# Depthwise stage: numbering the places of a patch by columns, and storing four neighbouring columns from one partition

### What does this kernel compute?

```python
def _L3_conv_ref(x, A_kernel, B_kernel, gate_A_kernel, gate_B_kernel, W_out, b_out, T):
    ...
    gate_B = jax.nn.sigmoid(ifft_real(gB_f[None] * x_f))      # depthwise convolution, 7 x 7 taps
    b_spatial = ifft_real(B_f[None] * x_f)                    # depthwise convolution, 7 x 7 taps
    ...
    b_t = b_spatial * gate_B
    ...
    log_values = log_z + jnp.log(jax.nn.softplus(h_tilde_seq) + EPS)
    log_h = heinsen_scan_log(log_coeffs, log_values)
    h_final = jnp.exp(log_h[-1])
    return h_final @ W_out + b_out
x = x + _L3_conv_ref(_gn(x), L3_conv_A_kernel, ..., L3_conv_b_out, 8)
```

### Which lines change?

Place `i` of a patch is now column `i // 8`, row `i % 8`. The transposes write their 128 places by field, group of 4 rows and patch, so that a write has runs of 4 elements. `hid` holds 4 rows of a column next to each other, and is written by two half-size VectorE operations instead of one. A projected tile has on each partition one patch and row, and in its four blocks four neighbouring columns. The residual still comes in four transfers, now of 128 partitions each; the tile is stored in one transfer with runs of 2 KB instead of four with runs of 512 B.

```diff
@@ spread_taps
-                    oy, ox = divmod(spot + i, PATCH)
+                    ox, oy = divmod(spot + i, PATCH)
@@ depthwise_layer
-        hid = m.sb("hid", [128, 2, SPOTS, PX])
+        hid = m.sb("hid", [128, 2, SPOTS // 4, PX, 4])
...
-        p_turn = [m.ps(f"p_turn{i}", [128, PATCH, 2 * SPOTS]) for i in range(2)]
+        p_turn = [m.ps(f"p_turn{i}", [128, 2, 2, SPOTS // 4, 4, 4]) for i in range(2)]
+        by_patch = [t[:, :, :, :, :, :].rearrange("p h f s a y -> p h f (s a y)") for t in p_turn]
...
@@ load_residual
                 for d in range(4):
-                    sp.dma_start(xr[d * PX:(d + 1) * PX, w % 4], cells[(1 - x) * SHIFT + d][:, y:y + 4]).then_inc(r_loaded[w % 4], 16)
+                    sp.dma_start(xr[:, w % 4, d], cells[(1 - x) * SHIFT + d][:, y:y + 4]).then_inc(r_loaded[w % 4], 16)
@@ store
                 sp.wait_ge(added, w + 1)
-                for d in range(4):
-                    sp.dma_start(out[0, r * PATCH + y:r * PATCH + y + 4].rearrange("y (a d) c -> d a y c", d=PATCH)[x + d],
-                                 outs[d * PX:(d + 1) * PX, w % 4]).then_inc(stored[w % 4], 16)
+                cells = out[0, r * PATCH + y:r * PATCH + y + 4].rearrange("y (a d) c -> a y d c", d=PATCH)
+                sp.dma_start(cells[:, :, x:x + 4].rearrange("a y d c -> a y (d c)"),
+                             outs[:, w % 4].rearrange("p d c -> p (d c)")).then_inc(stored[w % 4], 16)
@@ turn
-                    mm = pe.transpose(p_turn[u % 2][:, i, :], cells, ident[:, :])
+                    places = p_turn[u % 2][:, i // 4, :, :, i % 4].rearrange("p f s y -> p (f s) y")
+                    mm = pe.transpose(places, cells, ident[:, :])
@@ project
                 for i in range(4):
-                    spot = (y + i) * PATCH + x
-                    mm = pe.matmul(p_out[w % 2][:, i, :], hid[:, r % 2, spot:spot + 4].rearrange("p s a -> p (s a)"),
+                    mm = pe.matmul(p_out[w % 2][:, i, :], hid[:, r % 2, (x + i) * 2 + y].rearrange("p a y -> p (a y)"),
                                    w_plain, start=True, stop=True)
@@ gate_first
-                act.activation(gate[:, u % 2], p_turn[u % 2][:, :, SPOTS:2 * SPOTS], ACT.Exp,
+                act.activation(gate[:, u % 2].rearrange("p (h n) -> p h n", h=2), by_patch[u % 2][:, :, 1], ACT.Exp,
@@ gated
-                dve.scalar_tensor_tensor(out=bt[:, u % 3], in0=p_turn[u % 2][:, :, 0:SPOTS], scalar=f_shift[:, 0:1],
-                                         in1=gate[:, u % 2], op0=ALU.add, op1=ALU.mult).then_inc(bt_made, 1)
+                dve.scalar_tensor_tensor(out=bt[:, u % 3].rearrange("p (h n) -> p h n", h=2), in0=by_patch[u % 2][:, :, 0],
+                                         scalar=f_shift[:, 0:1], in1=gate[:, u % 2].rearrange("p (h n) -> p h n", h=2),
+                                         op0=ALU.add, op1=ALU.mult).then_inc(bt_made, 1)
@@ softplus
-                dve.scalar_tensor_tensor(out=hid[:, r % 2, :, x:x + PATCH].rearrange("p s a -> p a s"), in0=bt[:, u % 3],
-                                         scalar=0.0, in1=soft[:, u % 2], op0=ALU.max, op1=ALU.add).then_inc(hid_made, 1)
+                for half in range(2):
+                    part, at = slice(half * BANK // 2, (half + 1) * BANK // 2), x + half * 4
+                    done = dve.scalar_tensor_tensor(out=hid[:, r % 2, :, at:at + 4].rearrange("p s a y -> p s (a y)"),
+                                                    in0=bt[:, u % 3, part].rearrange("p (s n) -> p s n", n=16), scalar=0.0,
+                                                    in1=soft[:, u % 2, part].rearrange("p (s n) -> p s n", n=16),
+                                                    op0=ALU.max, op1=ALU.add)
+                done.then_inc(hid_made, 1)
```

More of the change, by code:

```diff
@@ L1694, in depthwise_layer @@
         f_shift = m.sb("f_shift", [128, 2])
-        hid = m.sb("hid", [128, 2, SPOTS, PX])
+        hid = m.sb("hid", [128, 2, SPOTS // 4, PX, 4])
         room = m.sb("room", [128, 15, BANK])
-        gate, bt, soft = (room[:, a:z].rearrange("p n (a s) -> p n a s", s=SPOTS) for a, z in ((0, 2), (2, 5), (5, 7)))
+        gate, bt, soft = (room[:, a:z] for a, z in ((0, 2), (2, 5), (5, 7)))
         xr, outs = (room[:, a:z].rearrange("p n (a c) -> p n a c", c=CH) for a, z in ((7, 11), (11, 15)))
         p_conv = [m.ps(f"p_conv{i}", [128, 4, BLOCK_PY * PX]) for i in range(2)]
-        p_turn = [m.ps(f"p_turn{i}", [128, PATCH, 2 * SPOTS]) for i in range(2)]
+        p_turn = [m.ps(f"p_turn{i}", [128, 2, 2, SPOTS // 4, 4, 4]) for i in range(2)]
+        by_patch = [t[:, :, :, :, :, :].rearrange("p h f s a y -> p h f (s a y)") for t in p_turn]
+        og_turn = by_patch[0].rearrange("p h f n -> p (h f n)")[:, 0:2 * CH].rearrange("p (a n) -> p a n", a=2)
         p_out = [m.ps(f"p_out{i}", [128, 4, CH]) for i in range(2)]
@@ L1713, in depthwise_layer @@
         og_final = m.sb("og_final", [KTAPS, CH])
-        og_room = hid[:, :, :, :].rearrange("p r s a -> p (r s a)")
+        og_room = hid[:, :, :, :, :].rearrange("p r s a y -> p (r s a y)")
         og_taken = 0
@@ L1802, in _ @@
                     sp.wait_ge(og_final_ready, 1)
-                    sp.wait_ge(stored[0], 64)
-                    sp.wait_ge(stored[2], 64)
+                    sp.wait_ge(stored[0], 16)
+                    sp.wait_ge(stored[2], 16)
                     store_origin(HALO, 0, SIDE - HALO)
             for s in range(4):
-                sp.wait_ge(stored[s], 64 * (total // 4))
+                sp.wait_ge(stored[s], 16 * (total // 4))
             store_origin(0, ROWS - HALO, HALO)
@@ L1836, in turn @@
                     cells = raw[:, patch, :] if u // units % 2 else raw[:, :, patch]
-                    mm = pe.transpose(p_turn[u % 2][:, i, :], cells, ident[:, :])
+                    places = p_turn[u % 2][:, i // 4, :, :, i % 4].rearrange("p f s y -> p (f s) y")
+                    mm = pe.transpose(places, cells, ident[:, :])
                 mm.then_inc(turned, 1)
             def project(w):
-                r, x, y = w // 4, w // 2 % 2 * 4, w % 2 * 4
+                r, x, y = w // 4, w // 2 % 2 * 4, w % 2
                 pe.wait_ge(hid_made, 4 * r + 4)
@@ L1853, in turn_origin @@
                 for i in range(2):
-                    mm = pe.transpose(p_turn[0][:, i, :], og_xs[:, i, :], ident[:, :])
+                    mm = pe.transpose(og_turn[:, i, :], og_xs[:, i, :], ident[:, :])
                 mm.then_inc(og_turned, 1)
@@ L2036, in residual @@
                 if w >= 4:
-                    dve.wait_ge(stored[w % 4], 64 * (w // 4))
+                    dve.wait_ge(stored[w % 4], 16 * (w // 4))
                 dve.tensor_tensor(outs[:, w % 4], p_out[w % 2][:, :, :], xr[:, w % 4], ALU.add).then_inc(added, 1)
@@ L2051, in origin_window @@
                     chained(dve.tensor_copy(og_win[:, :, first:first + k],
-                                            p_turn[0][:, part, base:base + span * k].rearrange("p (y d) -> p y d", d=k)))
+                                            og_turn[:, part, base:base + span * k].rearrange("p (y d) -> p y d", d=k)))
                 chained(dve.tensor_reduce(og_sum, og_kern[:, 1, :], mybir.AxisListType.X, ALU.add))
```

### What does the profiler show before the change?

One profiled execution on the slowest core, in us unless ns is written; L12 is line 12 of the kernel. 1 busy time (PEld: TensorE's weight loads), 2 busy tenths in 40 slices (PEclk: granted clock), 3 DMA queues, 4 the chain that ended last, 5 costly groups with the idle time before them and its releaser, 6 DMA issues. The chain is left out here.

```text
span 4778.3 us, 107900 instructions
## 1 busy us (share of the span) xinstructions
PE 4404.8 (92%) x36006; PEld 3300.3 (69%) x36006; DVE 3389.0 (71%) x9795; ACT 2866.4 (60%) x6430; POOL 2616.7 (55%) x2043
## 2 busy tenths in 40 slices
PE   6999999999999999777899989999749997999995
PEld 5777777777777777544677766777423446999995
DVE  7888888888888888651566666666427994666766
ACT  0888888888888888412333333333326883666665
POOL 0999999999999999402233322333105661122222
PEclk8999999999999999887899999999879998999997
DMA  7222222222222222497322222222566887999995
GB/s 312 66 74 75 74 75 74 76 73 74 74 75 74 76 73 77 173 383 258 108 72 73 71 86 69 71 73 71 203 229 212 291 292 254 268 287 292 289 290 131
DMA packets 754787, 713.02 MB, mean 149 GB/s; under 512 B 60694, under 2 KB 635413, under 8 KB 745688
## 3 DMA queue, kind: packets, MB, share of 16 engines
q1 hardware_dynamic: 735723, 672.74, 45.7%
q10 hardware_dynamic: 14717, 20.01, 1.2%
q0 software_dynamic: 3808, 13.47, 0.7%
HBM read 506.70 MB, written 199.29 MB: 148 GB/s over the span
## 5 line engine op out<-in xcount | busy, mean ns | idle before, releaser
L309 POOL TENSOR_TENSOR at_bias<-at_tri,at_mask 128x1024 f32<-128x1024 f32 x512 | 1216.9, 2377 | 26.3 <-DMA at_mask<-in_L_conv_mask_bias_dram 10.6
L427 ACT ACTIVATE at_probs<-at_neg_s,at_neg_max 128x256 f32<-128x256 f32 x2048 | 870.9, 505 | 0.7 <-DVE at_neg_max L478 0.7
L478 DVE CUSTOM_DVE_ANT_0 at_neg_s<-at_p_s,at_bias 128x256 f32<-128x256 f32 x2048 | 759.8, 418 | 7.6 <-PE at_p_s L350 2.9
L301 POOL TENSOR_TENSOR at_paired_t<-at_probs_t 128x512 f32<-128x512 f32 x512 | 658.2, 1286 | 9.1 <-ACT at_probs_t L419 4.9
L969 ACT ACTIVATE ml_h<-ml_p_turns,l_b 128x512 f32<-128x512 f32 x384 | 263.8, 687 | 608.9 <-PE ml_p_turns L928 608.9
L361 PE MATMUL at_p_t<-all_ident,at_probs 128*128 128x128 f32 x4096 | 628.2, 276 | 0.6 <-DVE at_probs_t L486 0.4
L361 PEld LDWEIGHTS at_p_t<-all_ident,at_probs 128*128 128x128 f32 x4096 | 476.0, 141 | 131.7 <-issue 104.1
L1070 POOL TENSOR_TENSOR ml_x2t<-ml_z,ml_xb 128x512 f32<-128x512 f32 x128 | 163.9, 1280 | 677.6 <-DVE ml_z L1036 677.6
L937 PEld LDWEIGHTS ml_p<-l_w1s,ml_h 128*128 128x128 f32 x4096 | 471.9, 192 | 52.7 <-issue 52.7
L1997 POOL TENSOR_TENSOR dw_room<-dw_room,all_b_plain 128x512 f32<-128x512 f32 x128 | 178.1, 1392 | 592.1 <-DMA dw_room<-x3t 592.0
L928 PE MATMUL ml_p_turns<-ml_h,l_w 128*128 128x512 f32 x1024 | 487.2, 599 | 2.3 <-DVE ml_h L1002 2.3
(11 more groups left out here) (230 smaller groups left out, 9168.8 us busy)
## 6 DMA issues: line engine op xcount, KB each, us to landing
dw_xw<-planes SPq DMA_DIRECT2D x128, 528.0 KB, 4.7
sp_xs<-x SPq DMA_DIRECT2D x128, 512.0 KB, 9.1
dw_wts<-patch_w SPq DMA_DIRECT2D x128, 512.0 KB, 6.2
planes<-pw_plane SPq DMA_DIRECT2D x128, 264.0 KB, 3.0
in_xs<-in_x_dram SPq DMA_DIRECT2D x32, 1024.0 KB, 7.7
at_xs<-in_x_dram SPq DMA_DIRECT2D x256, 128.0 KB, 2.5
at_kvs<-in_L_conv_kv_x_dram SPq DMA_DIRECT2D x256, 128.0 KB, 2.7
at_mask<-in_L_conv_mask_bias_dram SPq DMA_DIRECT2D x256, 128.0 KB, 3.3
```

Source lines behind the costliest of these rows:

```text
L301: pool.tensor_tensor(paired_t[:, n % 2, part], probs_t[:, n % 3, part, 0], probs_t[:, n % 3, part, 1], ALU.add).then_inc(paired, 1)
L309: pool.tensor_tensor(bias[:, n % 2, part], tri[:, part], mask[:, n % 4].unsqueeze(1).broadcast_to((128, 4, COLS)), ALU.add).then_inc(maske ...
L427: e = act.activation(probs[:, h, qh, :], neg_s[:, n % 2, h, qh, :], ACT.Exp, bias=neg_max[:, n % 2, i:i + 1], scale=-1.0)
L478: t = dve.tensor_tensor_reduce(neg_s[:, n % 2, h, qh, :], p_s[h][:, qh, :], bias[:, n % 2, i, :], -1.0, 3.0e38, ALU.add, ALU.min, neg_max[ ...
```

### What were the times without the change?

| | |
|---|---|
| time, median of 3 runs | 4782.44 us (4778.90 to 4783.41) |
| profiled execution: its time, its span | 4780.51 us, 4778.3 us |
| PE, PEld busy | 4404.8 us (92%), 3300.3 us (69%) |
| DVE, ACT, POOL busy | 3389.0 us (71%), 2866.4 us (60%), 2616.7 us (55%) |
| granted TensorE clock, mean | 0.957 |
| DMA | 713.02 MB, mean 149 GB/s |

### Faster or slower?

The kernel needs nearly the same time, 0.18% less.

| | before | changed |
|---|---|---|
| time, median of 20 runs each | 4782.06 us | 4771.31 us |
| ratio | | 0.9982 (95% interval 0.9974 to 0.9991) |
| profiled execution, its span | 4778.3 us | 4766.5 us |

The change makes the kernel faster by 0.18% (0.09% to 0.26%), 8.6 us by the ratio and 10.8 us by the medians.

A forecast was written before the change was run, and what follows sets the result against it. The prediction took TensorE to set the pace for most of the depthwise stage and SyncE's issues after the last convolution. Sum: 4782.4 - 9 - 8 - 4 = about 4762 us, range 4748 to 4774 us.

The forecast's parts named there:

- about 4 us: At the very end of the kernel: one store issue a tile instead of four takes away about 4 us.
- that SyncE paces the units after the last convolution: After the last convolution: SyncE's eight issues, 3.8 us a tile, set the pace; some 10 tiles save 0.9 us each, 9 us.
- the 3.3 us of ScalarE and VectorE: After the last convolution: tiles that still have activations fall back to the pace of ACT and DVE, about 3.3 us.
- 2.4 us of issues a tile: SyncE's queue after the last convolution: five issues a tile instead of eight, 2.4 us instead of 3.8.
- 8 us less: Last six tiles, which only project and store: each saves up to 1.4 us, 8 us in all.
- TensorE sets the pace where the convolutions run: Most of the depthwise stage: TensorE is busy 100.00 of 100.00 us and does not wait for DMA, so no gain expected.
- The stated way to a slower kernel: Transposes writing PSUM in runs of 4: at 1.53 times the cost they grow by 84 us, about 4845 us; slower: 0.08.
- the 0.9 that had been forecast: VectorE's transposed write after the change: two half-size operations with runs of 16 take about 0.9 us together, off the path.

### Why the forecast had the right sign and twice the gain

**What made the kernel faster: fewer store issues, about half of it at the very end.** With the one-transfer store put alone into the kernel before, the time was 4772.5 us, ratio 0.9982 (0.9973 to 0.9992), the same as with the whole change. From the start of the last residual addition to the end the old kernel took 11.9 us, because SyncE was still working through twenty store issues of 9.69 us: the addition ended at 4767.06 us, and the last store was issued at 4772.2. In the changed kernel it ended at 4759.79, and the last store was issued at 4759.8. In all six profiled kernels that store a tile in one transfer it is 7.3 to 7.4 us. These 4.5 us are the part of the gain that every such run shows. The forecast had "about 4 us" here. The rest of the 8.6 to 10.8 us is not placed as surely. One more part, about 1 us, shows in every such run: from the first matmul of the stage to the first turn after the last convolution it took 681.5 us before and 680.0 to 680.8 in these six, one execution each, where the forecast had nothing.

**The step that failed: that SyncE paces the units after the last convolution.** The forecast read from the last 20 us of the timeline that SyncE, at 3.8 us a tile, is never free, and took the tiles before them, some 10 of them, to be paced by it too, so that they would fall back to the 3.3 us of ScalarE and VectorE and give 9 us. The 15 units of that stretch went from 65.1 to 60.6 us, 4.3 to 4.0 us a unit. Its own figures spoke against it: 4.4 us a tile was read from the trace, and SyncE's issues make 3.8. What the engines waited for was there to be read in the trace of the kernel before, from 4680 us (the first line) and 4684 us to the end; columns are total us, times and longest:

```profile
DVE dw_room L2038 <- DMA out_dram<-dw_room: 10.1, 4, 3.2
SPq L1774 <- DVE dw_room L2038: 8.1, 8, 2.1
```

SyncE can make a unit wait only through the residual addition (L2038), which needs the residual loaded, with the bias added to it, and an earlier tile stored. That addition waited for a transfer four times, and all four lie behind the last turn (at 4754.82, 4758.68, 4762.52 and 4766.37 us); in the 15 units it never did, and there the queue waited for VectorE instead. The pace is a loop over three engines. Here is one round of it in the chain of waits of the changed kernel (start, length, what):

```profile
4714.81 1.13 PE dw_p_out L1849 x8
4715.94 0.89 PE dw_p_turn L1840 x8
4716.85 0.78 ACT dw_room L1910
4717.63 0.52 ACT dw_room L1924
4718.15 0.52 ACT dw_room L1915
4718.66 0.53 ACT dw_room L1928
4719.25 0.31 issue
4719.56 0.42 DVE dw_hid L2035
4719.97 0.67 DVE dw_room L2017
4720.73 1.22 issue
4721.95 0.69 DVE dw_room L2046
4722.78 2.05 PE dw_p_out L1849 x8
```

The projection waits for an addition, the next turn stands behind the projection on TensorE, the activations wait for the turn, and the next addition stands behind the softplus write, the gate product and the magnitude (the 1.22 us of "issue" cover its run, 1.36 us instead of 0.69 as a bias addition of GpSimd ran beside it) on VectorE. One round is 8.0 us and serves two units, since the tiles alternate between two PSUM buffers. No engine is full (VectorE, the busiest, has 30.22 of 40 us), and yet the units come no faster. The chain of the kernel before runs through the same steps. The proof is in moving one thing, in the changed kernel: with the addition put ahead of those three VectorE operations, after the last convolution only, and SyncE's issues left alone, the 15 units took 47.1 us instead of 60.6 and the kernel 4761.4 us. With SyncE relieved instead (the residual in one transfer, two issues a tile and not five) they took 65.4 us, and with the store alone changed in the kernel before 68.8 us, far from the 50 us that 3.3 us a unit would make.

**The term that was mis-sized: 2.4 us of issues a tile, and how many tiles feel it.** It was worked out as five issues of 0.48 us. The new form of the transfers costs 0.60 us an issue, so a tile costs about 3.2 us. And of the six tiles after the last turn only the last three come at SyncE's pace: their additions stood 3.8 to 3.9 us apart before and 3.4 to 3.6 after. Three tiles times 0.4 us make 1.2 us, and the stretch went from 23.8 to 22.9 us, where 8 us less had been forecast. With the residual's loads in the old form their issue was back at 0.43 us, and the stretch 21.3 us.

**What held.** TensorE sets the pace where the convolutions run: it is busy 99.6 to 100 of 100 us before and after, and the lower DMA share there (1.03 to 0.93) went with no more than the 1 us above. The Trainium skill, "Perfetto Trace Analysis", section "DMA Optimizations", recommends larger transfers where a kernel is DMA-bound; by that rule, the trace agrees, since TensorE waited for a transfer once in this stage, 6.0 us before and 6.2 after, and larger stores gave that stretch 1 us of 681. The stated way to a slower kernel, scattered PSUM writes that stretch the transposes, did not happen: 157.7 us before and 156.0 after. VectorE's `hid` write fell from 1.21 to 1.12 us a unit on average. With nothing beside it in the last units it takes 0.76 us against 1.05 before, less than the 0.9 that had been forecast; beside a bias addition of GpSimd it takes up to 1.83 us, and that raises the average.

**What stays open.** Of the 11.8 us between the two profiled executions 4.5 lie in the 15 units. VectorE's write stands once in each round of two units, and is 0.3 us shorter with nothing beside it, which by estimate is about 2 us of them. Whether the change gives them is not shown: with the loads in the old form and everything else as in the changed kernel the units took 66.9 us in the profiled execution, and in three kernels whose SyncE had less to do than in the changed one they took 65 to 69 us at a granted clock of 0.71 to 0.76, against 0.83. In those most additions come in pairs, 2.7 to 2.9 us apart and then 5 to 7.5. What the clock costs there is open too: with six added matmuls a unit it was 1.00 and the units took 60.4 us, but the added matmuls took time of their own. What decides between the pairs and the more even spacing was not found. The order of VectorE's operations was changed only together with the rest of the change, and not in the kernel before. And each kernel was profiled once: with the store alone changed, the profiled execution took 4.8 us more than the median, as much as the difference that is in question.

### What carries over to other kernels?

- A queue that is solid in the last microseconds need not be the pace of the stretch before; look at what the queue itself waits for, and take the spacing of the tiles from the whole stretch.
- Where no engine is full, follow the chain of waits once round until it comes back to the same instruction: the length of the round over the number of units that it serves is the pace. The order of operations on one engine is often what closes the loop; here a change of that order was worth about as much again as the change studied, 4761.4 against 4771.3 us.
- Count issues at the cost of their new form: four stores of 128 partitions and 512 B runs instead of one of 2 KB runs made the kernel 3% slower, as the issuing engine then held back the whole stage (4926.6 us).
- Before calling a gain inside a stage real, compare the profiled execution with the kernel's median: differences of about 4 us in one stretch were no larger than that between one execution and its kernel's median.

### What did the runs show of the hardware that was not expected?

- The time that SyncE's queue spends on one issue hangs on the form of the transfer. Medians in these kernels: 0.43 us for 64 KB to 32 partitions with four runs of 512 B each; 0.60 us for 64 KB to 128 partitions with one run of 512 B, the partitions stepping through memory in two levels (32 by 4); 0.54 to 0.60 us for a store of 256 KB with runs of 2 KB in the same two levels; 0.32 us for a load of 256 KB to 128 partitions with runs of 2 KB at one even step. So neither the bytes nor the number of partitions sets it alone, and the expectation that partitions do did not hold. The loads beside it seem to play a part too: the same store took 0.54 us beside loads of the old form and 0.60 us beside loads of the new one.
- A softplus write of the same 512 elements a partition took 1213 ns on average with single scattered elements and 2 x 558 ns with runs of 16. These averages hold two cases. With nothing beside it in the last 15 units it took 1.03 to 1.06 us before and 0.76 us for both halves after. Beside a bias addition of GpSimd (about 1.27 us at its shortest) it took 1.27 to 2.16 us before and up to 1.83 us after. The magnitude, 0.69 us by itself, took up to 1.76 us in that case. The gate product and the residual addition, which read PSUM, kept their 0.72 to 0.75 us and 0.68 us in both kernels. Lines of the kernel before (a write with nothing beside it, then a bias addition and the write beside it) and of the changed kernel (a write with nothing beside it):

```profile
4717.11 1.05 DVE L2030 SCALAR_TENSOR_TENSOR dw_hid<-dw_room 128x512 f32<-128x512 f32 x1 [2.92 <-ACT dw_room L1926]
...
4728.14 1.26 POOL L1997 TENSOR_TENSOR dw_room<-dw_room,all_b_plain 128x512 f32<-128x512 f32 x1 [2.69 <-DMA dw_room<-x3t]
4728.16 2.16 DVE L2030 SCALAR_TENSOR_TENSOR dw_hid<-dw_room 128x512 f32<-128x512 f32 x1
```

```profile
4728.94 0.76 DVE L2035 SCALAR_TENSOR_TENSOR dw_hid<-dw_room 128x256 f32<-128x256 f32 x2 [1.93 <-ACT dw_room L1928]
```
